# Transposes, gates and copies one tile later at the ends of both attentions

## What was changed

At attention A's end TensorE takes the transposes of tile s-3 and the gate of tile s-4 in step s (s-2 and s-3 before), and ScalarE the copy of tile s-3 (s-2 before). At attention B's end TensorE takes the transposes of tile s-4 and the gate of tile s-5 (s-3 and s-4 before). ScalarE's step lt took the copy of tile lt-4 ahead of Identity and Square, and `end_rstd` of tile lt-2 at its end; now it takes the copy of tile lt-5 behind Identity, Square and `rstd`, and `end_rstd` of tile lt-3 behind that. No instruction is added or dropped, and no buffer changes.

```diff
@@ attention A, TensorE
-        for s in range(NLT + 3):
+        for s in range(NLT + 4):
...
-            if s >= 3:
-                end_gate(e, 1, s - 3, TAIL_A[s - 3])
-            if 2 <= s < NLT + 2:
-                end_transpose(e, 1, s - 2, TAIL_A[s - 2])
+            if s >= 4:
+                end_gate(e, 1, s - 4, TAIL_A[s - 4])
+            if 3 <= s < NLT + 3:
+                end_transpose(e, 1, s - 3, TAIL_A[s - 3])
@@ attention B, TensorE
-        for s in range(NLT + 4):
+        for s in range(NLT + 5):
...
-            if s >= 4:
-                end_gate(e, 3, s - 4, s - 4)
-            if 3 <= s < NLT + 3:
-                end_transpose(e, 3, s - 3, s - 3)
+            if s >= 5:
+                end_gate(e, 3, s - 5, s - 5)
+            if 4 <= s < NLT + 4:
+                end_transpose(e, 3, s - 4, s - 4)
@@ attention A, ScalarE
-        for s in range(NLT + 2):
+        for s in range(NLT + 3):
             if s < NLT:
                 end_rstd(e, 1, s, TAIL_A[s])
-            if s >= 2:
-                end_copy(e, 1, s - 2, TAIL_A[s - 2])
+            if s >= 3:
+                end_copy(e, 1, s - 3, TAIL_A[s - 3])
@@ attention B, ScalarE
         for lt in range(NLT):
-            if lt >= 4:
-                end_copy(e, 3, lt - 4, lt - 4)
             e.wait_ge(sm["b_oproj"], lt + 1)
...
             if lt > 0:
                 rstd(lt - 1)
-            if lt >= 2:
-                end_rstd(e, 3, lt - 2, lt - 2)
+            if lt >= 5:
+                end_copy(e, 3, lt - 5, lt - 5)
+            if lt >= 3:
+                end_rstd(e, 3, lt - 3, lt - 3)
         rstd(NLT - 1)
-        for lt in range(NLT - 2, NLT):
-            end_copy(e, 3, lt - 2, lt - 2)
-            end_rstd(e, 3, lt, lt)
+        for lt in range(NLT, NLT + 3):
+            end_copy(e, 3, lt - 5, lt - 5)
+            end_rstd(e, 3, lt - 3, lt - 3)
```

## What the kernel has to compute

```python
x = x + attn_a(_layernorm(x), ...)          # softmax(q k.T / 8), 16 heads of 64, then @ w_out.T + b_out
x = x + ffn(_layernorm(x), ...)             # 8 experts, top 2 by sigmoid(x @ gate_W), and a shared expert
x = x + attn_b(_layernorm(x), ...)          # causal, position bias; ends in layernorm(out @ Wo, g, b)
x = x + ffn(_layernorm(x), ...)             # the same ffn once more
```

## The kernel as it stood

| what | value |
|---|---|
| time, median of 3 runs | 1903.17 us (1893.81 to 1915.9) |
| profiled execution, its own time | 1891.97 us |
| its span on the slowest core | 1890.4 us |
| spans of the eight cores | 1841.5 to 1890.4 us |
| TensorE matmul busy | 1495.9 us (79%) |
| VectorE busy | 1212.9 us (64%) |
| ScalarE busy | 1064.5 us (56%) |
| GpSimd busy | 446.6 us (24%) |

### One profiled run, no edit

One profiled execution on the slowest core, in us unless ns is written; L12 is line 12 of the kernel. 1 busy time (PEld: TensorE's weight loads), 2 busy tenths in 40 slices (PEclk: granted clock), 3 DMA queues, 4 the chain that ended last, 5 costly groups with the idle time before them and its releaser, 6 DMA issues.

```text
span 1890.4 us, 35373 instructions; the slowest of 8 cores (1841.5 to 1890.4 us)
## 1 busy us (share of the span) xinstructions
PE 1495.9 (79%) x11723; PEld 723.9 (38%) x11723; DVE 1212.9 (64%) x1741; ACT 1064.5 (56%) x1823; POOL 446.6 (24%) x459
## 2 busy tenths in 40 slices
PE   2598988988968996988787598777778869887870
PEld 1222222222222233346555244444444434555620
DVE  4478888888848866633334865777676975333357
ACT  0588988988999934112221355889897752212200
POOL 4200000000000012226654733000000213555552
PEclk9888988988969996999998799999999979989985
DMA  7543133133235704437986646931220124868688
GB/s 191 118 84 62 33 63 62 35 62 62 66 69 168 88 1 135 164 113 251 303 271 217 221 134 125 179 98 55 90 68 24 49 87 172 273 211 305 224 273 303
DMA packets 87665, 260.37 MB, mean 138 GB/s; under 512 B 26012, under 2 KB 30620, under 8 KB 79298
## 3 DMA queue, kind: packets, MB, share of 16 engines
q0 software_dynamic: 49952, 151.94, 32.8%
q1 hardware_dynamic: 34082, 93.57, 14.5%
q10 hardware_dynamic: 3456, 12.58, 1.8%
HBM read 338.54 MB, written 76.62 MB: 220 GB/s over the span
## 4 chain that ended last, share of the span: by engine, by line
PE 46%; ACT 15%; DVE 14%; issue 13%; DMA 9%; another core or an unknown queue 1%; POOL 1%; SPq 0%; DVEq 0%; ACTq 0%; POOLq 0%
PE psB L962 8%; ACT arC L1530 7%; PE psA L1148 6%; PE psB L1162 6%; PE psA L1046 4%; ACT arD L1454 4%; PE psA L1104 3%; DVE stream L1951 3%; PE psB L970 3%; DMA arC<-w_b,widx 3%; PE psB L1123 2%; PE psB L1046 2%; PE psA L1229 2%; DMA arA<-tbl 2%; DMA arA<-ys,arC 1%
## 5 line engine op out<-in xcount | busy, mean ns | idle before, releaser
L1487 ACT ACTIVATE arD<-psA,b1all 128x128 bf16<-128x128 f32 x312 | 89.0, 367 | 373.2 <-PE psA L1148 223.3
L1530 ACT ACTIVATE arC<-psA 128x1024 bf16<-128x1024 f32 (+1 forms) x320 | 262.2, 908 | 32.2 <-PE psA L1299 17.8
L1917 DVE COPY arA<-psB 128x1024 f32<-128x1024 f32 x78 | 95.6, 1225 | 236.7 <-PE psB L1162 192.7
L2041 DVE TENSOR_TENSOR arD<-arC,arA 128x1024 bf16<-128x1024 bf16 (+1 forms) x320 | 189.9, 610 | 80.6 <-ACT arC L1530 68.7
L962 PE MATMUL psB<-xnT,arC 128*128 128x512 bf16 x768 | 223.7, 394 | 5.1 <-DVE xnT L586 3.4
L1742 DVE TENSOR_REDUCE Sa<-arC 128x1 f32<-128x1024 f32 x128 | 155.5, 1215 | 48.9 <-ACT arC L1460 47.0
L1742 DVE TENSOR_REDUCE Sa<-xn_tok 128x1 f32<-128x1024 f32 x128 | 155.4, 1214 | 42.9 <-ACT xn_tok L1460 40.0
L1454 ACT ACTIVATE arD<-psA 128x1024 bf16<-128x1024 f32 x171 | 180.5, 1055 | 1.4 <-PE psA L1050 1.1
L1046 PE MATMUL psA<-arA 64*128 64x512 bf16 x342 | 137.2, 403 | 32.7 <-DMA arB<-arA 13.3
L1299 PE MATMUL psA<-arA,arC 64*128 64x512 bf16 (+3 forms) x640 | 117.0, 357 | 46.3 <-ACT arC L1530 41.7
L615 POOL TENSOR_SCALAR arA<-stream,Sa 128x1024 bf16<-128x1024 f32 x24 | 28.6, 1193 | 459.1 <-ACT Sa L609 459.1
(11 more groups left out here) (348 smaller groups left out, 2921.3 us busy)
## 6 DMA issues: line engine op xcount, KB each, us to landing
ys<-arA SPq DMA_DIRECT2D x78, 512.0 KB
w_b<-W_t POOLq DMA_DIRECT2D x16, 1024.0 KB, 13.5
stream<-x SPq DMA_DIRECT2D x24, 512.0 KB, 6.1
stream<-out_ln_b POOLq DMA_DIRECT2D x16, 512.0 KB, 47.7
arA<-tbl SPq DMA_DIRECT2D x8, 1024.0 KB, 5.8
out<-stream ACTq DMA_DIRECT2D x16, 512.0 KB
arC<-w_inT_t POOLq DMA_DIRECT2D x24, 256.0 KB, 3.8
xn<-arA SPq DMA_DIRECT2D x24, 256.0 KB, 2.8
```

The source lines that it names most:

```text
L1530: e.activation(ering[:, r % 3, :, a:512], sbank(n)[:, :, a:512], AF.Exp, bias=-CSTAB, scale=0.125).then_inc(sm["b_exp"], 1)
L2041: e.tensor_tensor(pring[:, r % 4, :, a:512], ering[:, r % 3, :, a:512], ebv(g, x0, 512 - a), Alu.mult).then_inc(sm["b_mul"], 1)
```

## Timing with the edit

Change in run time: +2.2%.

The changed kernel took 1941.14 us (median; 1898.49 us before, over the same number of runs). The ratio is 1.0224, with a 95% interval of 1.0166 to 1.0282: slower by about 43 us. The prediction was 1938 us, 1922 to 1957.

The account below looks back on a forecast made before the run. Attention B's end, where VectorE was nearly always busy, was to be bound by a closed loop through TensorE and ScalarE: 26.5 us plus 6 for the clock plus 2.5 at attention A's end, 35 us, so 1938 us, range 1922 to 1957.

Parts of the forecast that it names:

- the loop: Attention B's end: projection, Identity, Square, copy, gate and next projection run in series; ten steps each grow about 2.95 us, 29.5 us.
- The credit of 3 us for the ends: Attention B's end: 3 us back from earlier first projections and no VectorE backlog behind the last, leaving 26.5 us.
- The clock: Attention B's end: TensorE idles about 4 us per step, some projections run partly at 1.2 GHz; 6 us, 0 to 24 possible.
- one more round of transposes, copy and gate: Attention A's end: one more round left behind the last end_rstd, 2.5 us added, and nothing won elsewhere.
- The way to the other side: Attention B's end: fewer TensorE waits, no norm collision, 0.8 us saved on 14 tiles, 1892 us; faster by over 1%: 0.03.

## Review

### Why the prediction was right, and which of its terms was off

**The main cause.** At attention B's end ScalarE's copy of an old tile moved behind Identity and Square of the newest tile. TensorE has the gate that needs this copy between two projections. So projection s, Identity and Square of s, the copy, the gate and projection s+1 ran one after the other, and attention B's end went from 98.4 to 142.5 us. With the copy alone moved that way in the kernel before, and nothing a tile later, it took 146.2 us and the whole kernel 1.0186 of its time. With the copy alone put back ahead of Identity in the changed kernel it took 86.8 us. That the loop forms, and over ten steps, was forecast rightly.

**The loop's length.** The prediction added up 8.3 us per step at full clock, from durations of the kernel before, and 26.5 us for the stage. With 20 additional matmuls per step, whose results nothing reads, keeping the clock up in TensorE's wait, a step took 8.12 us, and the stage was 24.7 us longer than before. The credit of 3 us for the ends was about right: the part behind the last projection shrank by 2.8 us.

**The clock.** This was the mis-sized term: 6 us, with up to 24 called possible, where the runs show 19.4. The 19.4 us are what those additional matmuls gave back. The prediction took it that some projections would run partly at 1.2 GHz. On the slowest core all ten behind a wait did, and each lost 1.7 to 2.2 us (5.30 to 5.78 us against 3.62); over the eight cores it was 76 of 80. On the slowest core a stretch of about 3.8 us without matmuls cost the clock in every step, in half of them only once TensorE had started again. The Trainium skill ("TensorE: Matmul & The Clock Gate", section on HAM oscillation) tells of a kernel whose wait in each tile makes every next burst start at half rate, so that the cost comes back once per tile. This trace agrees on the cost, with low-clock matmuls in each of the slowest core's ten steps, but not on the start: in five of them TensorE started again at 2.4 GHz, and the clock fell about 1.5 us later.

**Attention A.** The prediction gave +2.5 us for one more round of transposes, copy and gate at the end, and no gain elsewhere. The round is there, 2.5 us, and the later steps are unchanged (about 3.25 us per tile in both kernels). But the stage grew by only 0.9 us. The traces show most of the difference in its first part: TensorE used to wait there, 1.1 us for the first norm and 0.3 us for the first copy, and now has a projection in that place. No run tried this by itself.

**The sum.** By stages it is 24.7 + 19.4 + 0.9 = 45 us, against about 43 us measured on the whole and 35 us forecast. The total fell into the range since the clock's shortfall was within the allowance made for it. That 1941 us lies within 3 us of the forecast 1938 us is in part luck: the forecast started from 1903.17 us, the median of three runs, and over six runs the kernel before took 1898.49 us, so that a loss 8 us larger than forecast came out as nearly the same time.

**The way to the other side.** The prediction named it: less waiting, and no more collision between GpSimd's norm and VectorE's small operations, 0.8 us on each of 14 tiles, 11 us in all. The collision is real, on 12 of 16 tiles, and it is gone from the changed kernel. With the copy left ahead of Identity, later transposes, gates and `end_rstd` made attention B's end 11.6 us shorter than before, while VectorE's small products took 9.8 us less; the whole kernel, at 0.9959 of its time before (0.9899 to 1.002), was not clearly faster. In the change as it was made, this gain was buried under the loop. Which of the later steps moves the norm out of the way was not tried by itself.

### What to carry to other kernels

When work is shifted to a later step, check its place within the step too: follow each wait from engine to engine, and ask whether an instruction that an engine waits for now stands behind work that needs this same engine's newest result. One copy placed behind two reads of the newest tile turned an overlapped pipeline into a chain, while the same shift with the copy left ahead shortened the stage. When TensorE gains an idle stretch in every step, count the clock as a term of its own, from the slow matmuls' length: here it was nearly half of the loss.

### What the runs showed of the hardware that was not expected

- On the slowest core, idle stretches of about 3.8 us in steps of about 10.2 us took TensorE's clock from 2.4 to 1.2 GHz in all ten steps. In half of them it was still at 2.4 GHz when TensorE started, and fell about 1.5 us into the new work. The fall is not certain: on four other cores one projection each kept 2.4 GHz (on core 3 the one at 1499.5 us took 3.62 us at a granted clock of 1.00, behind the same wait of 3.81 us). Before the change, with waits of about 1 us in steps of 5.3 us, the granted clock was 1.00 from 1475 to 1530 us.
- In the changed kernel, 20 matmuls per step whose results nothing reads (3.41 us) made attention B's end 19.4 us shorter, with the granted clock at 1.00.
- A VectorE product of one element per partition took 0.96 us instead of 0.15 when it met GpSimd's norm, and ended with it (1511.03 and 1511.02 us). It did so on 12 of 16 tiles on every core. The Trainium skill ("GPSIMD Engine Reference", section on specifications) says of GpSimd's SBUF interfaces: "Shared with VectorE (contention with DVE instructions in a 2-port perf mode or with two SBUF inputs)". The trace agrees: the product has two inputs in SBUF, while the batch-norm statistics, with one, keep their 0.69 us beside a norm in the changed kernel:

```profile
1529.55 1.19 POOL L615 TENSOR_SCALAR arA<-stream,Sa 128x1024 bf16<-128x1024 f32 x1 [8.62 <-ACT Sa L609]
1529.65 0.69 DVE L593 BATCH_NORM_STATS2 bnst<-stream 128x6 f32<-128x512 f32 x1
```
